# Last block of 512 queries taken as two halves of 256, with the output stage of the remaining two token tiles spread over five engines

**Trace summary.** One profiled execution on the slowest core, in us unless ns is written; L12 is line 12 of the kernel. 1 busy time (PEld: TensorE's weight loads), 2 busy tenths in 40 slices (PEclk: granted clock), 3 DMA queues, 4 the chain that ended last, 5 costly groups with the idle time before them and its releaser, 6 DMA issues.

```text
span 1063.2 us, 28553 instructions; the slowest of 8 cores (1060.1 to 1063.2 us)
## 1 busy us (share of the span) xinstructions
PE 927.2 (87%) x11648; PEld 493.8 (46%) x11648; DVE 344.6 (32%) x599; ACT 947.8 (89%) x1030; POOL 98.4 (9%) x148
## 2 busy tenths in 40 slices
PE   2799898999899999888899999988899998988751
PEld 1445555555454455444444545444444455444320
DVE  3525666562512212161021121241022111331276
ACT  2399899999999999999999999999999999999400
POOL 3201110110000012000001101000001110000040
PEclk9899999999999999999999999999999999999975
DMA  8502229210000000002200000012100000022002
GB/s 199 135 2 79 82 84 196 81 60 23 2 2 2 2 2 1 2 2 80 80 2 2 2 1 2 1 41 83 39 2 2 2 1 2 2 76 80 6 0 80
DMA packets 12222, 41.07 MB, mean 39 GB/s; under 512 B 2112, under 2 KB 2240, under 8 KB 11968
## 3 DMA queue, kind: packets, MB, share of 16 engines
q1 hardware_dynamic: 7920, 25.74, 7.8%
q0 software_dynamic: 4176, 13.50, 5.2%
HBM read 35.96 MB, written 8.39 MB: 42 GB/s over the span
## 4 chain that ended last, share of the span: by engine, by line
ACT 74%; PE 10%; issue 10%; DVE 4%; DMA 1%; POOL 1%; DVEq 0%; SPq 0%; POOLq 0%; ACTq 0%
ACT ptu L633 74%; PE ob L407 2%; PE spa L560 1%; PE spb L560 1%; DMA xbuf<-x_own 1%; PE sda L330 1%; PE sdb L372 1%; PE sdb L352 1%; DVE r1u L429 1%; PE sda L372 1%; DVE lnst L418 0%; PE sda L320 0%; DVE lnst L419 0%; DVE hr L517 0%; DVE hz L513 0%
## 5 line engine op out<-in xcount | busy, mean ns | idle before, releaser
L633 ACT ACTIVATE ptu<-spa 128x1024 bf16<-128x1024 f32 x512 | 590.1, 1153 | 26.1 <-PE spa L560 26.1
L633 ACT ACTIVATE ptu<-spb 128x1024 bf16<-128x1024 f32 x512 | 591.9, 1156 | 3.4 <-PE spb L560 3.4
L407 PE MATMUL ob<-vab,ptu 128*128 128x65 bf16 x8192 | 409.8, 195 | 2.6 <-issue 1.9
L407 PEld LDWEIGHTS ob<-vab,ptu 128*128 128x128 bf16 x8192 | 298.9, 98 | 210.6 <-issue 210.6
L560 PE MATMUL spb<-qt,k2t 64*128 64x512 bf16 x1024 | 201.0, 380 | 39.5 <-ACT ptu L633 34.4
L560 PE MATMUL spa<-qt,k2t 64*128 64x512 bf16 x1024 | 201.0, 380 | 27.4 <-ACT ptu L633 21.1
L560 PEld LDWEIGHTS spb<-qt,k2t 64*128 64x128 bf16 x1024 | 63.3, 92 | 132.2 <-issue 114.8
L560 PEld LDWEIGHTS spa<-qt,k2t 64*128 64x128 bf16 x1024 | 62.5, 92 | 113.3 <-issue 94.5
L639 POOL TENSOR_SCALAR lnve<-lnmv 128x1 f32<-128x1 f32 x48 | 14.0, 291 | 636.4 <-DVE lnmv L421 636.4
L598 DVE RECIPROCAL zrec<-ob 128x8 f32<-128x8 f32 x24 | 5.0, 208 | 183.6 <-PE ob L407 183.6
L591 DVE TENSOR_TENSOR oacc<-oacc,ob 128x520 f32<-128x520 f32 x50 | 34.8, 696 | 79.9 <-PE ob L407 79.4
(11 more groups left out here) (71 smaller groups left out, 463.6 us busy)
## 6 DMA issues: line engine op xcount, KB each, us to landing
xbuf<-x_own SPq DMA_DIRECT2D x32, 512.0 KB, 4.4
xbuf<-x_oth SPq DMA_DIRECT2D x16, 512.0 KB, 3.9
out<-xbuf POOLq DMA_DIRECT2D x16, 512.0 KB, 3.4
wqb<-wq POOLq DMA_DIRECT2D x8, 256.0 KB, 6.7
wpb<-wp POOLq DMA_DIRECT2D x1, 2048.0 KB, 20.6
boutbc_s<-boutbc SPq DMA_DIRECT2D x1, 512.0 KB, 10.6
wkb<-wk POOLq DMA_DIRECT2D x1, 256.0 KB, 8.1
winb<-win POOLq DMA_DIRECT2D x1, 256.0 KB, 5.5
```

Of the source, the lines that this page charges most:

```text
L407: r = te.matmul(osum[:, hd, c * 65:(c + 1) * 65], ptu[:, g % NPT, hd * 512 + c * 128:hd * 512 + (c + 1) * 128], vab[:, a + i, :], start=(i ...
L633: sc.activation(ptu[:, g % NPT, :], sps[g % 2][:], AF.Exp, scale=0.125).then_inc(ex, 1)
```

**Starting point.**

| what | before |
|---|---|
| time, median of three runs | 1066.75 us (1064.77 to 1098.64) |
| the profiled execution's own time | 1064.69 us |
| its span on the slowest core | 1063.2 us |
| spans of the eight cores | 1060.1 to 1063.2 us |
| TensorE matmul busy | 927.2 us (87%) |
| ScalarE busy | 947.8 us (89%) |
| VectorE busy | 344.6 us (32%) |
| GpSimd busy | 98.4 us (9%) |
| share of ScalarE in the chain that ended last | 74% |

**Task.**

```python
q = jnp.einsum('bnd,hkd->bnhk', r, query_proj)      # 16 heads of 64
k = jnp.einsum('bmd,dk->bmk', r, key_proj)          # one key head for all
v = jnp.einsum('bmd,dv->bmv', r, value_proj)        # one value head for all
sim = jnp.einsum('bnhk,bmk->bnhm', q, k) / 8
o = jnp.einsum('bnhm,bmv->bnhv', softmax(sim), v)
attn = jnp.einsum('bnhv,dhv->bnd', o, output_proj)
...
s = jnp.einsum('btd,dm->btm', x, Win) + bin_        # 64 numbers of each token
h = relu(s[..., None] * W1 + b1)                    # 16 of each of the 64
g = jnp.einsum('btmh,mh->btm', h, W2) + b2
ffn = jnp.einsum('btm,md->btd', g, Wout) + bout
...
x = x + attn(layernorm(x))
x = x + ffn(layernorm(x))
```

**Modification.** Block 3 is no longer eight segments of one head pair and 512 queries, but eight of two head pairs and 256 queries: four for the first half of the queries, four for the second. A step has the same size. So Q of block 3 comes two at a time and earlier (`later_order`), and block 2's output stage goes into block 3's first four segments. Token tiles 12 and 13 (the first half) have their output stage in the last four segments, and tiles 14 and 15 have six of the eight chunks of their output projection there (oq). What is left of tiles 14 and 15 stands behind the steps as code of its own. It uses the PSUM tiles of the scores, adds `bout` by a matmul with a row of ones (float32), moves one transposed tile by ScalarE, computes the relu of the feed-forward part on ScalarE and its weighted sum on VectorE, and stores half tiles from two DMA queues (SyncE, ScalarE). The feed-forward operations of tiles 12 and 13 are 256 wide.

```diff
@@ -38,8 +40,20 @@
 SEG_OF = [s for s in range(len(SEGS)) for _ in range(SEG_AT[s + 1] - SEG_AT[s])]
 
 
+LAST = NK - 1
+
+GROUPS = [[4 * b + t for t in range(4)] for b in range(LAST)] + [[12, 13], [14, 15]]
+GROUP_OF = {t: gi for gi, ts in enumerate(GROUPS) for t in ts}
+
+
 def last_part(s):
     return SEGS[s][3] == 32
+
+
+def queries_of(s):
+
+    k, i, a, b = SEGS[s]
+    return [("Q", k, c) for c in ([i] if k < LAST else [2 * (i % 4), 2 * (i % 4) + 1])]
 
 
...
@@ -68,30 +82,41 @@
     return o + q(1, 0) + [("ot", 0, hp) for hp in range(NHP - 1)]
 
 
-def output_order(b):
-
-
-    k = b + 1
+def output_parts(b):
+
     op = [[("op", 4 * b + t, h) for h in range(2)] for t in range(4)]
     rt = [("rt", 4 * b + t, 0) for t in range(4)]
     fo = [("fo", 4 * b + t, h) for t in range(4) for h in range(2)]
-    part = [op[0], op[1], rt[0:1] + op[2], rt[1:2] + op[3], rt[2:4], [("s2", b, 0)], fo[0:4], fo[4:8]]
+    return [op[0], op[1], rt[0:1] + op[2], rt[1:2] + op[3], rt[2:4], [("s2", b, 0)], fo[0:4], fo[4:8]]
+
+
+def later_order():
+
+
+    queries = [("Q", 1, c) for c in range(1, NHP)] + [("Q", k, c) for k in (2, 3) for c in range(NHP)]
     o = []
-    for j in range(NHP):
-        if k < NK:
-            o += [("Q", k, j + 1)] if j < NHP - 1 else [("Q", k + 1, 0)] if k + 1 < NK else []
-        if j or k == NK:
-            o += [("ot", k, j - 1)] if k < NK else [("ot", b, NHP - 1)] if j == 0 else []
+    for p in range(24):
+        k, i = 1 + p // NHP, p % NHP
+        if i == 0:
+            o += [("ot", k - 1, NHP - 1)]
+            parts = output_parts(k - 1)
+        for _ in range(1 + p % 2):
+            o += [queries.pop(0)] if queries else []
+        o += [("ot", k, i - 1)] if i else []
+        if k < LAST:
+            o += parts[i]
+        elif i < 4:
+            o += parts[2 * i] + parts[2 * i + 1]
         else:
-            o += [("ot", b, NHP - 1)]
-        o += part[j]
-    return o
-
-
-
-USES = phase_a_order()
-for _b in range(NK):
-    USES += output_order(_b)
+            o += [[("op", 12, 0), ("op", 12, 1), ("op", 13, 0), ("op", 13, 1)],
+                  [("rt", 12, 0), ("rt", 13, 0), ("s2", 3, 0)],
+                  [("fo", t, h) for t in (12, 13) for h in range(2)],
+                  [("oq", t, h) for t in (14, 15) for h in range(2)]][i - 4]
+    return o + [("ot", LAST, NHP - 1)]
+
+
+
+USES = phase_a_order() + later_order()
 USE_NO = {u: n for n, u in enumerate(USES)}
 
...
@@ -243,6 +269,7 @@
         hz = [sbuf(f"hz{q}", [128, NTW], F32)[:, :] for q in range(2)]
         hr = [sbuf(f"hr{q}", [128, NTW], F32)[:, :] for q in range(2)]
         gacc = [sbuf(f"gacc{q}", [128, NTW], F32)[:, :] for q in range(2)]
+        zt = [hz[0][:, 0:256], hz[0][:, 256:512], hz[1][:, 0:256], hz[1][:, 256:512]]
         warm = sbuf("warm", [128, 1], F32)
         r2t = r1t[:, 4]
...
@@ -358,20 +398,21 @@
                     view = bank[:, :].bitcast(BF16)
                     for c in range(4):
                         r = te.transpose(view[:, c * 128:(c + 1) * 128], on[:, b % 2, c, :], identb[:])
-                elif kind == "op":
+                elif kind in ("op", "oq"):
                     blk, t = a // 4, a % 4
-                    done = USE_NO["ot", blk, NHP - 1]
+                    heads = NHP if kind == "op" else NHP - 2
+                    done = USE_NO["ot", blk, {0: NHP - 1, 12: 3, 14: 6}[a // 2 * 2 if blk == LAST else 0]]
                     yield [free, ("sev", done + 1)]
                     if a == 0 and b == 0:
                         te.wait_ge(wpl, 16)
                     wait_ev(te, n - 2)
                     wait_ev(te, done)
-                    for c in range(DCH):
+                    for c in range(heads):
                         if c:
                             yield []
                         r = te.matmul(bank[:], ot[:, blk % 2, c, t * 128:(t + 1) * 128],
                                       wpb[:, c, b * 512:(b + 1) * 512],
-                                      start=(c == 0), stop=(c == DCH - 1))
+                                      start=(c == 0), stop=(c == heads - 1))
                 elif kind == "s2":
                     yield [("sev", n)]
                     if a == 0:
...
@@ -380,15 +421,16 @@
                     for j in range(DCH):
                         if j:
                             yield []
-                        r = te.matmul(bank[:], winb[:, j, :], r2t[:, j, :],
+                        w = 128 * len(GROUPS[a])
+                        r = te.matmul(bank[:, 0:w], winb[:, j, :], r2t[:, j, 0:w],
                                       start=(j == 0), stop=(j == DCH - 1))
                 else:
-                    blk, t = a // 4, a % 4
-                    yield [free, ("g2c", blk + 1)]
+                    gi, t = GROUP_OF[a], a % 4
+                    yield [free, ("g2c", gi + 1)]
                     if a == 0 and b == 0:
                         te.wait_ge(woutl, 16)
                     wait_ev(te, n - 2)
-                    te.wait_ge(g2c, blk + 1)
+                    te.wait_ge(g2c, gi + 1)
                     r = te.matmul(bank[:], g2b[:, t * 128:(t + 1) * 128],
                                   woutb[:, b * 512:(b + 1) * 512], start=True, stop=True)
                 r.then_inc(smd, 1)
...
@@ -466,8 +508,14 @@
                 elif kind == "Q":
                     v.tensor_copy(qt[:, a % 2, b, :], bank[:]).then_inc(sev, 1)
                 elif kind == "ot":
-                    v.tensor_copy(ot[:, a % 2, b, :], bank[:, :].bitcast(BF16)[:, 0:512]).then_inc(sev, 1)
-                elif kind == "op":
+                    src = bank[:, :].bitcast(BF16)[:, 0:512]
+                    if a < LAST:
+                        v.tensor_copy(ot[:, a % 2, b, :], src).then_inc(sev, 1)
+                    else:
+                        i, q0 = b % 4, 256 * (b // 4)
+                        v.tensor_copy(ot[:, a % 2, 2 * i:2 * i + 2, q0:q0 + 256],
+                                      src.rearrange("p (c t) -> p c t", c=2)).then_inc(sev, 1)
+                elif kind in ("op", "oq"):
                     t = a % 4
                     if b == 0:
                         v.wait_ge(xl[t], tile_val(NTILES + a))
...
@@ -550,16 +600,21 @@
                     k, hp, a, b = SEGS[s]
                     r = g + 2 - SEG_AT[s]
                     if r == 0:
-                        wait_ev(te, USE_NO["Q", k, hp])
+                        wait_ev(te, max(USE_NO[q] for q in queries_of(s)))
                     if k == 0 and hp == 0 and (a + r) % 4 == 0:
                         wait_ev(te, USE_NO["K", (a + r) // 4, 0])
                     if g >= 0:
                         te.wait_ge(ex, g + 1)
                     mc = a + r
                     for hh in range(2):
+                        rows = slice(64 * hh, 64 * hh + 64)
+                        if k < LAST:
+                            q = qt[rows, k % 2, hp, :]
+                        else:
+                            i, q0 = hp % 4, 256 * (hp // 4)
+                            q = qt[rows, k % 2, 2 * i:2 * i + 2, q0:q0 + 256]
                         mm = te.matmul(sps[g % 2][:, hh * 512:(hh + 1) * 512],
-                                       k2t[hh * 64:hh * 64 + 64, mc * 128:(mc + 1) * 128],
-                                       qt[hh * 64:hh * 64 + 64, k % 2, hp, :], start=True, stop=True)
+                                       k2t[rows, mc * 128:(mc + 1) * 128], q, start=True, stop=True)
                     mm.then_inc(smm, 1)
                 else:
...
@@ -578,6 +633,39 @@
                         pv_half(te, s, h)
                 run(gen, counts["pe1"].get(g, 0))
             run(gen, 1 << 20)
+
+            wait_ev(te, USE_NO["ot", LAST, NHP - 1])
+            for t in GROUPS[-1]:
+                for h in range(2):
+                    for c in (NHP - 2, NHP - 1):
+                        r = te.matmul(sps[t % 2][:, h * 512:(h + 1) * 512],
+                                      ot[:, LAST % 2, c, t % 4 * 128:(t % 4 + 1) * 128],
+                                      wpb[:, c, h * 512:(h + 1) * 512], start=(c == NHP - 2),
+                                      stop=(c == NHP - 1))
+                r.then_inc(opt, 1)
+            for n, t in enumerate(GROUPS[-1]):
+                te.wait_ge(xad, n + 1)
+                for h in range(2):
+                    te.matmul(sps[t % 2][:, h * 512:(h + 1) * 512], ones1[:],
+                              boutbc[0:1, h * 512:(h + 1) * 512], start=True, stop=False)
+                te.wait_ge(nrm, NTILES + t + 1)
+                view = side[n][:, :].bitcast(BF16)
+                for j in range(DCH):
+                    r = te.transpose(view[:, j * 128:(j + 1) * 128], r1u[:, t % 2, j * 128:(j + 1) * 128],
+                                     identb[:])
+                r.then_inc(rtt, 1)
+            te.wait_ge(rta, 1)
+            te.wait_ge(rtv, 1)
+            for j in range(DCH):
```

(97 more changed lines are left out.)

**Forecast.** ScalarE's exponentials were taken to bound the steps, with an unhidden tail behind them. The tail's four parts fall from 67.3 to 33 us, about 34 us less, with a microsecond or two lost at most: 1033 us, between 1024 and 1046.

**Outcome.** Change in run time: -3.0%.

The changed kernel takes 1034.59 us (median), the kernel before 1067.42 us (the runs shown above and one more); the ratio is 0.9697, with an interval from 0.967 to 0.9724. The profiled execution of the changed kernel took 1033.43 us, with a span of 1031.9 us on its slowest core (1028.9 to 1031.9 us on the eight).

What follows compares the result with a forecast made beforehand.

Steps and rivals of the forecast that it cites:

- ScalarE is the limit under the steps: Between 700 and 900 us ScalarE is busy 199.64 of 200 us, with 218 exponentials, one each 0.92 us.
- nothing hides what follows: Behind the last exponential, 67.3 us from reciprocal to span's end run mostly one engine after another, for four token tiles.
- The tail after: From last reciprocal to span's end in the changed kernel: four parts, together 33 us for 67.3 us before.
- Up to the first projection: First part of the tail, from the last reciprocal: stays at 2.2 us.
- Projections, norms and feed-forward input: Second part of the tail: 16 us for 36.6, with two tiles and two of eight projection chunks remaining.
- The bias matmuls lie beside the norm: In the tail's second part, the matmuls adding the bias were to lie beside the norms.
- Feed-forward part: Third part of the tail: eight sums of 256 columns behind ScalarE's relu, 5.3 us for 14.6.
- Output matmuls, sums and stores: Last part of the tail: four sums at 0.65 us, a first matmul and a 5.6 us store; 9 us for 14.0.
- A loss of a microsecond or two at most: Under the last block's steps: more side work for TensorE and VectorE in four segments costs at most that.
- The strongest way to no gain: Squeezed output stages stall the last block: 256 exponentials every 1.06 instead of 0.92 us, 36 us lost, time 1069 us.

**Why the prediction was right.**

**The main cause.** The time fell from 1067.42 to 1034.59 us because the work behind the last exponential, 67.3 us in the kernel before, is 28.6 us now. Most of that is the split: with the split alone the stretch is 43.6 us and the time 1049.2 us (ratio 0.9837 for 0.9697 of the whole change). The other 15.0 us are the spreading of the last two tiles over the engines. Put back singly, the relu on ScalarE is worth 6.4 us (1040.99 us without it) and the half stores from two queues some 4 us (1038.87 us without them); 1.9 us more is a norm that no longer runs beside GpSimd's bias addition (2.75 us with the split alone, 0.81 us in the whole change), and the rest was not taken apart. Of this gain 6.6 us are lost again in waits under the steps, which come with the split: with most of GpSimd's addition left out for tiles 8 to 13 the time is 1028.0 us.

**Point by point.**

- That ScalarE is the limit under the steps (busy 199.64 of 200 us between 700 and 900 us before) and nothing hides what follows: right. The split alone takes work from behind the steps, adds none of the new code, and gains 17 us.
- The tail after, from the last reciprocal to the end, was put at 33 us in four parts (they add up to 32.5). Up to the first projection 2.2 us were expected and 2.2 us measured. Projections, norms and feed-forward input: 16 and 15.1; the norms took 0.81 us each, as expected, because GpSimd adds no bias beside them any more. The bias matmuls lie beside the norm, as expected, but only just: they end as the norm of tile 15 does. Feed-forward part: 5.3 and 5.2. Output matmuls, sums and stores: 9 and 6.0. This last term was mis-sized: the price of the store was taken from the last store of the kernel before, 5.6 us from issue to the end, and the change issues its stores elsewhere. With the old store put back, 6.5 us stood behind the last sum instead of 2.7, which covers the error of 3 us.
- "A loss of a microsecond or two at most" under the last block's steps, from the side work squeezed in there: this is the step that failed. It was read from VectorE's share of busy time, 40.66 of 200 us, which is an average. What counted was one operation: a norm that takes 0.81 us alone and 2.76 us beside GpSimd's addition, with TensorE's next transposes waiting for it. In the kernel before, the four norms under the last block's steps took 0.80 or 0.81 us each: the additions ahead of them had ended 2 us or more before (that of 844.25 us before the norm of 850.66 us). In the squeezed order six norms stand there, with a mean of 2.11 us, and the transposes of two tiles follow each other at once. With most of the addition left out the norm took 0.81 us, ScalarE's waits fell from 6.4 to 0.2 us and the time to 1028.0 us. The price itself could have been read beforehand, behind the last exponential of the kernel before: the norm at 1011.53 us, 0.13 us behind an addition, took 2.75 us.
- The two errors have opposite signs: the tail came out some 4 us shorter than forecast, under the steps 6.4 us were lost instead of one or two, and the sum of 1033 us was met to within 2 us. That the total agrees so closely is luck; the size and place of the gain were understood, the loss was not.
- The strongest way to no gain was said to be that the squeezed work slows each of the last block's 256 exponentials from 0.92 to 1.06 us, 36 us in all. Stalls did come, but a sixth of that, 6.4 us, and not spread over the steps: two waits make up 4.2 us.

The Trainium skill bears on the failed step. Its page SBUF — State Buffer, section "Who interferes with whom", says that VectorE and GpSimd share a pair of SBUF ports as an exclusive lock, that a tensor_scalar (the norm is one) can be an operation that needs it, and that the one that comes second blocks until the first is through. The trace agrees in kind: the norm that started 0.13 us after the addition did not end before it, but 0.55 us after it (841.40 and 840.85 us); a norm held up as a whole would have ended 0.81 us after, and no run here shows why it is less. The Trainium skill's page DMA: Bandwidth & Descriptors, section "Issuing engine by pattern", says that the queues of SyncE and ScalarE are generally faster than GpSimd's; the trace agrees in direction, 2.7 us against 6.5 us behind the last sum, though with half the size of each transfer.

**What to carry to other kernels.**

If a pipeline hides the output stage of one block under the next, cut the last block so that only a small part stands behind the end; the gain is the hidden part of the tail, which can be read from the timeline beforehand, less what the squeezed side work costs under the steps (here 38.8 us of tail less, and 6.6 us of waits). Before squeezing side work into fewer steps, look for the operation that others stand behind and that takes longer beside another engine's work, not at the engine's mean busy share: the pace here gave a norm one step of 0.92 us, and it took as long as three. For the little that remains at the end, give each engine one stage of a chain, and price the last store from the queue that will issue it.

**What the runs showed of the hardware.**

- A 128x1024 norm on VectorE, under the last block's steps and behind them, takes 0.80 or 0.81 us, and 2.75 to 2.77 us when GpSimd's 128x1024 addition (2.33 to 2.35 us) has started 0.13 or 0.14 us before it.
- A store issued by GpSimd holds up the end of the program longer than its landing tells. With the old stores (512 KB each) put back, the profile gives 3.2 us from issue to landing, while 6.0 us pass from the start of the last issue at 1031.83 us to the end of the span: 2.8 us behind the landing. In the changed kernel (256 KB each, last issue by ScalarE at 1029.3 us, landing after 2.3 us) it is 0.3 us. What fills the difference was not tested.
- Relu and copy on ScalarE right behind the exponentials cost nothing for the switch: the first relu starts 0.1 us after its last input matmul, and the only table load in the changed kernel's trace is at its start (1.28 us, at 3.62 us).
